# An audio tower on eight cores: keys and values apart, new orders of all engines, feed-forward steps of 1, 1 and 2 rows

**Profile.** One profiled execution on the slowest core, in us unless ns is written; L12 is line 12 of the kernel. 1 busy time (PEld: TensorE's weight loads), 2 busy tenths in 40 slices (PEclk: granted clock), 3 DMA queues, 4 the chain that ended last, 5 costly groups with the idle time before them and its releaser, 6 DMA issues.

```text
span 63.3 us, 1459 instructions; the slowest of 8 cores (61.9 to 63.3 us)
## 1 busy us (share of the span) xinstructions
PE 56.1 (89%) x431; PEld 37.1 (59%) x431; DVE 47.2 (75%) x228; ACT 31.4 (50%) x101; POOL 12.7 (20%) x25
## 2 busy tenths in 40 slices
PE   5999799799999989999999999997999999999000
PEld 3778688657688769966554665532643552658000
DVE  0095799949376998999799899985899767989200
ACT  2601372599999895499975577800485000000000
POOL 2030079650003538351200000000000000270000
PEclk9999999999999999999999999999999999999996
DMA  0788879100000000000000013320099898000310
GB/s 0 219 160 198 206 158 319 57 5 10 0 5 0 0 0 0 10 0 0 0 0 0 10 29 106 127 68 12 16 261 142 220 226 138 6 0 0 83 46 2
DMA packets 4269, 4.49 MB, mean 71 GB/s; under 512 B 633, under 2 KB 4134, under 8 KB 4262
## 3 DMA queue, kind: packets, MB, share of 16 engines
q1 hardware_dynamic: 3910, 4.13, 27.8%
q10 hardware_dynamic: 352, 0.27, 1.4%
HBM read 4.11 MB, written 0.29 MB: 69 GB/s over the span
## 4 chain that ended last, share of the span: by engine, by line
PE 36%; DMA 31%; DVE 12%; SPq 5%; issue 4%; ACT 3%; DVEq 0%
DMA cbc<-c_dram 15%; PE bank L463 10%; DMA c_dram<-cT 8%; DMA x_in<-in_x 8%; PE bank L419 7%; PE bank L477 5%; PE bank L401 4%; SPq L279 4%; PE bank L390 3%; PE bank L408 2%; DVE prod L936 2%; PE bank L314 2%; DVE prod L928 2%; DVE bn L747 2%; PE bank L392 1%
## 5 line engine op out<-in xcount | busy, mean ns | idle before, releaser
L463 PE MATMUL bank<-xT,w_sb 64*128 64x248 f32 (+1 forms) x96 | 15.2, 454 | 0.0
L615 ACT ACTIVATE hid<-bank,part 128x248 f32<-128x248 f32 (+1 forms) x26 | 12.7, 533 | 4.6 <-PE bank L463 4.5
L477 PE MATMUL bank<-hid,w_sb 128*64 128x248 f32 (+1 forms) x104 | 14.5, 425 | 0.1
L919 DVE TENSOR_SCALAR hid<-bank,part 128x248 f32<-128x248 f32 (+1 forms) x22 | 11.7, 561 | 0.8 <-PE bank L463 0.6
L641 POOL TENSOR_TENSOR rstd<-vin,half 124x2 f32<-124x2 f32 x12 | 8.4, 707 | 16.2 <-DVE vin L766 8.6
L477 PEld LDWEIGHTS bank<-hid,w_sb 128*64 128x64 f32 x104 | 7.0, 137 | 6.7 <-issue 2.5
L463 PEld LDWEIGHTS bank<-xT,w_sb 64*128 64x128 f32 x96 | 8.6, 186 | 3.3 <-issue 1.0
L314 PE MATMUL bank<-const-bfloat16-1.0 128*128 128x256 bf16 x46 | 8.6, 322 | 0.8 <-PEq L1037 0.8
L314 PEld LDWEIGHTS bank<-const-bfloat16-1.0 128*128 128x128 bf16 x46 | 5.2, 116 | 2.7 <-issue 1.1
L671 POOL TENSOR_TENSOR total<-acc,prod 128x248 f32<-128x248 f32 x2 | 1.5, 740 | 25.0 <-DVE acc L951 24.6
L928 DVE SCALAR_TENSOR_TENSOR prod<-bank,part,cbc 128x248 f32<-128x248 f32 (+1 forms) x9 | 5.0, 559 | 0.9 <-DMA cbc<-c_dram 0.4
(11 more groups left out here) (99 smaller groups left out, 74.9 us busy)
## 6 DMA issues: line engine op xcount, KB each, us to landing
cbc<-c_dram SPq DMA_DIRECT2D x8, 124.0 KB, 4.3
cbc<-c_dram SPq DMA_DIRECT2D x4, 248.0 KB, 5.1
w_sb<-in_w1T SPq DMA_DIRECT2D x4, 128.0 KB, 4.2
w_sb<-in_w2T SPq DMA_DIRECT2D x1, 512.0 KB, 5.1
x_in<-in_x SPq DMA_DIRECT2D x4, 125.0 KB, 4.9
out<-o SPq DMA_DIRECT2D x4, 56.0 KB
part<-in_by_part ACTq DMA_DIRECT2D x1, 206.0 KB, 2.9
rowp<-in_by_row SPq DMA_DIRECT2D x1, 116.5 KB, 5.3
```

The lines of the kernel that those rows point to most:

```text
L463: last = nc.tensor.matmul(product(name)[:, cols], w1_sb[half_rows(e2), slot, :], xT[s][half_rows(e2), :], start=True, stop=True)
L477: last = nc.tensor.matmul(ps[C * e2:C * e2 + C, 0:cols.stop - cols.start], w2_sb[:, 2 * pair + e2, k, :], hid[2 * (SLOTS * s + slot) + e2] ...
L615: last = nc.scalar.activation(hid[2 * (SLOTS * s + slot) + e2][:], product(name)[:, cols], ACT.Relu, bias=b1_sb[:, unit:unit + 1])
L919: last = nc.vector.tensor_scalar(hid[2 * (SLOTS * s + slot) + e2][:], product(name)[:, cols], b1_sb[:, unit:unit + 1], 0.0, ALU.add, ALU.max)
```

**Starting point.**

| what | value |
| --- | --- |
| time, median of 3 runs | 65.43 us (65.12 to 65.54) |
| profiled execution | 65.13 us |
| its span, slowest core | 63.3 us (cores 61.9 to 63.3) |
| TensorE matmuls busy | 56.1 us, 89% of the span |
| VectorE busy | 47.2 us, 75% |
| ScalarE busy | 31.4 us, 50% |
| GpSimd busy | 12.7 us, 20% |
| idle bf16 matmuls (line 314) | 46, mean 322 ns |
| chain that ended last | TensorE 36%, DMA 31%, VectorE 12%, SyncE's queue 5%, ScalarE 3% |
| broadcast of the gate's factors, 1-row step | 4 DMAs of 124 KB, median 4.3 us to landing |
| broadcast of the gate's factors, 2-row step | 4 DMAs of 248 KB, median 5.1 us to landing |

**Computes.**

```python
# x: (32, 250, 128); every row is independent
h = conv1d(sign(x), sign(kernel), VALID) + bias          # 3 taps, 128 -> 64 channels, 248 tokens
h = (h - moving_mean) * rsqrt(moving_var + 1e-3) + beta
# attention block on z = layernorm(h)
z = layernorm(z, ln1_g, ln1_b)
q, k, v = split(z @ qkv_w + qkv_b)
p = softmax(q @ k.T + bias_table[rel_idx]) * scale
h = h + layernorm((p @ v) @ proj_w + proj_b, ln2_g, ln2_b)
# feed-forward block: 8 experts, the two best are mixed
t = layernorm(h)
combine = top2_softmax(t @ Wg.T + bg)                    # (tokens, 8), two entries not zero
for e in range(8):                                       # every expert is computed for every token
    out += combine[:, e] * (relu(t @ W1[e].T + b1[e]) @ W2[e].T + b2[e])   # 64 -> 256 -> 64
h = h + out
```

**Patch.** Four things change together; the arithmetic stays.

1. The steps of the feed-forward part are 1, 1 and 2 rows instead of 1, 2 and 1. Row 3 alone (`DIRECT`) ends by the path in which the last pair is added inside TensorE's accumulation; row 2 gets the path with a sum of its own.
2. Keys and values of a row are two calls with banks of their own (before, both shared one bank per tile and one call).
3. All engine lists, the banks and the `warm` counts are new. VectorE gets evictions that were ScalarE's (some keys, values, one transposed probability tile, one transposed z), ScalarE gets more ReLUs (21 calls instead of 17, against VectorE's 11 instead of 15), and GpSimd gets `add_products(0)` and `add_products(5)`. Behind the first 24 idle matmuls 18 instead of 22 are left.
4. Rows are handled in the order 0, 2, 3, 1. All `comb_T` stand ahead of the first `weigh`, and the broadcasts are issued for step 2 first, then 0, then 1.

```diff
-STEP_ROWS = (1, 2, 1)
+STEP_ROWS = (1, 1, 2)
+DIRECT = (3,)
 BANKS = [
+    "qkvT zT0 k2_0 s5 v1_1 pT4 w1_5 xT3 w1_41 w1_36 cT0 w1_24 y8 w1_46 last2".split(),
+    "conv0 k0_0 s0 v3_1 k1_0 s3 xT0 w1_9 y1 w1_21 y5 out3".split(),
+    "inv zT2 k2_1 k3_0 s6 s2 pT2 gate0_0 w1_1 w1_34 w1_32 y2 w1_16 w1_28 out0".split(),
+    "kkW k0_1 s1 pT0 at0 at1 xT2 gate2_1 w1_38 w1_43 y10 w1_47 out2".split(),
+    "vW v0_1 zT3 zT1 v1_0 at3 w1_8 w1_44 gate1_1 cT1 y9 last1".split(),
+    "conv2 v0_0 s4 pT1 pT6 pT3 gate0_1 w1_12 w1_35 w1_37 cT2 gate1_0 last0 w1_17 w1_29 out1".split(),
+    "conv1 v2_0 k3_1 s7 pT5 w1_4 w1_13 gate2_0 w1_39 w1_42 y6 last3".split(),
+    "conv3 v2_1 v3_0 k1_1 pT7 at2 w1_0 w1_40 w1_45 w1_33 xT1 w1_25 y0 w1_20 y4".split(),
 ]
# SyncE
-combine_broadcast(0); combine_broadcast(1); combine_broadcast(2); store(0); store(2); store(1); store(3)
+combine_broadcast(2); combine_broadcast(0); combine_broadcast(1); store(0); store(2); store(1); store(3)
# TensorE
-def keys_values(b, warm=0):
-    banks = [free(f"kv{b}_{j}", warm if j == 0 else 0) for j in range(NJ)]
-    wait_drained(pe, "kkW")
-    pe.wait_ge(s_vw, 1)
...
+def keys(b, warm=0):
+    banks = [free(f"k{b}_{j}", warm if j == 0 else 0) for j in range(NJ)]
+    wait_drained(pe, "kkW")
+    wait_drained(pe, f"zT{b}")
+    for j in range(NJ):
+        fills(nc.tensor.matmul(banks[j][:, 0:T], kkW[half_rows(j), :], zT[b][half_rows(j), :],
+                               start=True, stop=True), f"k{b}_{j}")
+def values(b, warm=0):
+    banks = [free(f"v{b}_{j}", warm if j == 0 else 0) for j in range(NJ)]
+    pe.wait_ge(s_vw, 1)
+    wait_drained(pe, f"zT{b}")
+    for j in range(NJ):
+        fills(nc.tensor.matmul(banks[j][0:T, 0:2 * C], zT[b][half_rows(j), :],
+                               vW[half_rows(j), :, :].rearrange("p i c -> p (i c)"),
+                               start=True, stop=True), f"v{b}_{j}")
...
-attend(3); w1(2); w1(0); w1(4); x_T(1); w2(1); x_T(2); w1(6); w1(11); w1(13); gate(1); w1(12); x_T(3)
-comb_T(0); w2(0); w1(9); gate(2); w1(18); w1(22); comb_T(1); w1(10); w1(20); w2_last(0); w2(5); w2(2)
-comb_T(2); w1(14); w1(16); w1(8); w1(15); out_all(0); w2(4); w2_last(1); w2(9); w2(6); w2(8); w2_last(2)
-w2(10); w2_last(3); out_all(2); out_all(1); out_first(3); out_last(3)
+attend(3, warm=2); prob_T(3); prob_T(2); attend(2); x_T(0); attend(1); w1(2); gate(0); w1(4); w1(0); w1(6)
+x_T(3); x_T(2); w2(1); w1(20); gate(2); w1(17); w1(22); w1(19); w1(18); w1(16); w1(21); comb_T(2)
+comb_T(0); x_T(1); w2(2); gate(1); w1(12); w2(10); w2(6); comb_T(1); w2_last(0); w2(0); w2(8); w2(9)
+w1(8); w1(10); w1(23); w1(14); w2(5); w2(4); w2_last(2); w2_last(1); w2_last(3); out_all(0); out_all(2)
+out_first(3); out_all(1); out_last(3)
# VectorE
...
-gate_p1(2); relu(40); weigh(1); gate_p2(2); weigh(0); gate_parts(2); add_products(0); combine(2)
-weigh_last(0); weigh(2); add_products(1); add_last(0); relu(29); relu(33); relu(17); relu(30); finish(0)
-weigh(5); weigh(4); add_products(2); weigh_last(1); weigh(9); weigh(6); add_products(3); weigh(8)
-weigh_last(2); add_products(4); weigh(10); add_products(5); weigh_last(3); finish(2); finish(1)
-finish(3)
+gate_exp_sum(1); gate_p1(1); gate_p2(1); gate_parts(1); combine(1); weigh(2); weigh_last(0); weigh(0)
+weigh(1); weigh(8); add_products(1); add_last(0); weigh(10); relu(17); relu(20); weigh(9); weigh(6)
+add_products(4); weigh(5); weigh(4); add_products(2); add_products(3); weigh_last(2); weigh_last(1)
+add_last(2); weigh_last(3); finish_half(0); finish_half(2); finish(0); finish(2); finish_half(1)
+finish(1); finish(3)
# VectorE, new: evictions that ScalarE alone had
+def drain(name, dst, src, sign=1.0, add=0.0):
+    wait_filled(dve, name)
+    drains(nc.vector.tensor_scalar(dst, src, sign, add, ALU.mult, ALU.add), name)
+def finish_half(b):
+    wait_filled(dve, f"out{b}")
+    halves = product(f"out{b}")[0:T, 0:2 * NJ * C].rearrange("p (j i d) -> p j i d", j=NJ, i=2)
+    nc.vector.tensor_tensor(o_half[b][:], halves[:, :, 0, :], h2[b], ALU.add).then_inc(s_half[b], 1)
```

More of the change, by code:

```diff
@@ L45, with nth @@
 BANKS = [
[L46 to L54, removed]
-]
+    "qkvT zT0 k2_0 s5 v1_1 pT4 w1_5 xT3 w1_41 w1_36 cT0 w1_24 y8 w1_46 last2".split(),
[6 more added lines that the diff above has]
+    "conv3 v2_1 v3_0 k1_1 pT7 at2 w1_0 w1_40 w1_45 w1_33 xT1 w1_25 y0 w1_20 y4".split(),
+]
+ORDER = {
[19 rows of a table added]
+}
+def nth(kind, *key):
+    return ORDER[kind].split().index(".".join(str(k) for k in key)) + 1
 def in_bank(step):
@@ L162, in audio_tower @@
         o_sb = [sb(f"o{b}", [T, NJ, C]) for b in range(NB)]
-        o_half = [sb(f"o_half{b}", [T, NJ, C]) for b in range(ROWS_OF[-1][0])]
+        o_half = {b: sb(f"o_half{b}", [T, NJ, C]) for b in range(NB) if b not in DIRECT}
         gt, oh1, oh2, c1, c2, m8 = (
@@ L172, in audio_tower @@
         prod = [sb(f"prod{i}", [128, N[i // PAIRS]]) for i in range(STEPS * PAIRS)]
-        total = [sb(f"total{b}", [128, SEQ]) for b in range(ROWS_OF[-1][0])]
+        total = {b: sb(f"total{b}", [128, SEQ]) for b in range(NB) if b not in DIRECT}
         acc = [sb(f"acc{i}", [128, N[i // 2]]) for i in range(STEPS * 2)]
@@ L192, in audio_tower @@
         s_bns = sem("bn_shift_chain")
-        s_diag = sem("bn_diagonals_ready")
+        s_gain = sem("bn_gain_diagonal_ready")
+        s_shift = sem("bn_shift_diagonal_ready")
         s_ctr = [[sem(f"ln{i}_centred{b}") for b in range(NB)] for i in range(3)]
@@ L198, in audio_tower @@
         s_lnw = sem("ln_matrix_chain")
-        s_kk = sem("keys_ready")
         s_vw = sem("value_matrix_ready")
         s_sign = [sem(f"sign_ready{b}") for b in range(NB)]
[L202 to L205, removed]
+        s_st = sem("stats_ready")
+        s_ag = sem("moments_ready")
+        s_vin = sem("variance_ready")
+        s_pow = sem("rstd_ready")
         s_xn = sem("xn_ready")
@@ L223, in audio_tower @@
         s_acc = [sem(f"products_added{i}") for i in range(2 * STEPS)]
-        s_total = [sem(f"last_pair_added{b}") for b in range(ROWS_OF[-1][0])]
-        s_half = [sem(f"first_half_added{b}") for b in range(ROWS_OF[-1][0])]
+        s_total = {b: sem(f"last_pair_added{b}") for b in range(NB) if b not in DIRECT}
+        s_half = {b: sem(f"first_half_added{b}") for b in range(NB) if b not in DIRECT}
         s_out = sem("out_stored")
@@ L389, in keys_values @@
                 for j in range(NJ):
-                    nc.tensor.matmul(banks[j][:, 0:T], kkW[half_rows(j), :], zT[b][half_rows(j), :], start=True, stop=True)
-                for j in range(NJ):
-                    fills(nc.tensor.matmul(banks[j][0:T, 128:256], zT[b][half_rows(j), :],
+                    fills(nc.tensor.matmul(banks[j][0:T, 0:2 * C], zT[b][half_rows(j), :],
                                            vW[half_rows(j), :, :].rearrange("p i c -> p (i c)"),
-                                           start=True, stop=True), f"kv{b}_{j}")
+                                           start=True, stop=True), f"v{b}_{j}")
             def scores(b, warm=0):
                 banks = [free(f"s{NJ * b + j}", warm if j == 0 else 0) for j in range(NJ)]
-                pe.wait_ge(s_kk, b + 1)
+                for j in range(NJ):
+                    wait_drained(pe, f"k{b}_{j}")
                 for j in range(NJ):
@@ L405, in prob_T @@
                 ps = free(f"pT{i}", warm)
-                pe.wait_ge(s_exp, i + 1)
+                pe.wait_ge(s_exp, nth("exps", i))
                 for k in range(NJ):
@@ L426, in x_T @@
                 ps = free(f"xT{b}", warm)
-                pe.wait_ge(s_xn, b + 1)
+                pe.wait_ge(s_xn, nth("normalise_ffn", b))
                 for j in range(NJ):
@@ L520, in _ @@
             pe.wait_ge(s_chan, 16)
[L521 to L525, removed]
-            attend(3); w1(2); w1(0); w1(4); x_T(1); w2(1); x_T(2); w1(6); w1(11); w1(13); gate(1); w1(12); x_T(3)
-            comb_T(0); w2(0); w1(9); gate(2); w1(18); w1(22); comb_T(1); w1(10); w1(20); w2_last(0); w2(5); w2(2)
-            comb_T(2); w1(14); w1(16); w1(8); w1(15); out_all(0); w2(4); w2_last(1); w2(9); w2(6); w2(8); w2_last(2)
-            w2(10); w2_last(3); out_all(2); out_all(1); out_first(3); out_last(3)
+            qkv_weights(warm=1); conv(0); inv_rows(); shift(0); attn_weights(); value_weights(); conv(2, warm=6)
+            shift(2); conv(1); shift(1); conv(3, warm=6); shift(3); z_T(0); z_T(2, warm=3); keys(0); values(0)
+            values(2); keys(2); scores(0); z_T(3); scores(2); keys(3); values(3); z_T(1); prob_T(0); prob_T(1)
+            scores(3); keys(1); values(1); attend(0); prob_T(6); scores(1); prob_T(7); prob_T(5); prob_T(4)
+            attend(3, warm=2); prob_T(3); prob_T(2); attend(2); x_T(0); attend(1); w1(2); gate(0); w1(4); w1(0); w1(6)
[3 more added lines that the diff above has]
+            out_first(3); out_all(1); out_last(3)
         @block.scalar
@@ L544, in centre @@
             def centre(i, b, src):
```

(114 more changed lines are left out.)

60 lines of the change are left out of this document (20 added, 40 removed), and 19 rows, old and new, of the table ORDER.

**Estimate beforehand.** The prediction took TensorE's work from attention to the last output product as the bound. It summed 65.4 + 1.2 us, less a little for waits the old list had too, to 66.3 us, range 64.0 to 68.0 us.

**After the run.** Slower: a run takes 1.4% more time than it did.

| kernel | time, median | ratio to the kernel before |
| --- | --- | --- |
| before, same chip | 65.49 us (65.12 to 65.56) | 1 |
| changed | 66.84 us (66.26 to 67.61) | 1.0139 (1.0077 to 1.0202) |

The profiled execution of the changed kernel took 66.31 us, its slowest core 64.4 us. The median also holds two executions in which the clock of TensorE fell on two cores each; the ratio leaves them out, and 1.0139 x 65.4 us is 66.3 us.

What follows compares the result with a forecast made beforehand.

Steps and rivals of the forecast that it cites:

- The bound: From attention to the last output product, TensorE's work bounds the kernel; busy 7.92 of 8 us between 44 and 52 us.
- The gain in front: Before the first layer: keys not waiting for the value matrix, fewer idle matmuls, evictions moved to VectorE; wins 0.8 us.
- The transposes: comb_T(2) and comb_T(0), behind some 12 us of first-layer calls and other work, both come near 36.5 us.
- The first weighing: Needs the second half of step 0's factors, queued behind step 2's broadcast (four issues, 2.3 us); comes near 47.9 us.
- VectorE's list: Thirteen weighings, sums, two ReLU calls and finishes take about 12.3 us; last addition ends near 60.2 instead of 59.0 us.
- TensorE's waits: TensorE waits for drained banks before w1(8), has 9.6 us left behind that wait and isn't later than VectorE.
- The stores: At the kernel's end, four bunched stores cost no more than 0.3 us.
- The sum: Whole kernel: 65.4 + 1.2 us, less a little for waits the old list had too, gives 66.3 us.

**Why the total was right, and which terms were not.**

**The main cause.** In the changed kernel no gate-weighted product can be formed until the factors of step 0 have come back from DRAM, 12.3 us behind their transpose, in a queue with the double-sized broadcast of step 2. VectorE was idle for 6.75 us until 49.31 us, with its whole closing list of 12.50 us still ahead, and TensorE lost 1.85 and 1.22 us on banks that those weighings free. On the slowest cores the first weighing that wants the second half of step 0's factors runs at 49.31 us instead of 43.55 us, 5.8 us later: the write of the factors starts 3.05 us later, as both transposes come later in TensorE's list, and write to first use takes 2.7 us longer, behind the broadcast of step 2. Shown by taking the wait away: with the broadcasts fed from a parameter early, VectorE's last addition ended at 58.27 us (median of the cores) in the new order and at 58.24 us in the old one; with real factors it ended at 60.96 and 58.52 us. So the new order as a whole costs nothing by itself (0.4 us behind the start of the first layer, which it starts that much earlier), it exposes the arrival of the factors, worth 2.7 us; the old order, whose steps come in turn and whose first weighing ran at 41.0 us, exposed 0.3 us. In the total 1.3 us of this are hidden by a shorter tail behind VectorE's end.

**The bound.** The forecast held that TensorE's products bound both kernels and that only gaps and ends could move. The work did stay: TensorE's matmuls were busy 56.5 us against 56.1 us, and instructions of one kind took the same time. But TensorE did not bound the changed kernel throughout: between 44 and 52 us it was busy 6.15 of 8 us, against 7.92 before, and the chain that ended last ran through the factors' way to DRAM and back. With the factors early, the VectorE lists of both orders waited for TensorE and no longer for a DMA.

**The gain in front: right on the median core, not on the slowest.** It was put at 0.8 us by the start of the first layer. The median over the cores moved from 25.15 to 24.31 us, 0.84 us. But the cores spread over 1.3 us in the changed kernel (23.82 to 25.10), and the metric is the slowest: there it was 0.0 us.

**The transposes: nearly right.** Forecast near 36.5 us, measured 36.98 us on the slowest core, half a microsecond late because the gain in front was missing.

**The first weighing: 1.4 us too early in the forecast, the term that was too small.** The forecast was 47.9 us, by 9.1 us from write to first weighing as in the first step of the old kernel, plus four more issues of 0.58 us. Measured: 49.31 us on the slowest core, 47.6 to 49.3 us over the cores. The step was the right one, its size too small. Of the 1.4 us on the slowest core, 0.5 us is the later transpose, 0.5 us the way from the transpose to the start of the write (36.98 to 37.52 us), which the sum left out, and 0.4 us the queue: write to first weighing took 11.8 us, 2.7 us more than in the old kernel and not 2.3, mostly as the issues came every 0.65 us and one took 0.92 us.

**VectorE's list: right.** Forecast 12.3 us, measured 12.50 us, from 49.31 to 61.81 us. Its end was forecast at 60.2 us; the difference is the late start.

**TensorE's waits: one foreseen, one not.** The wait ahead of w1(8) was named and measured 1.85 us. A second one of 1.22 us ahead of w1(23), for the bank of a two-row product that is weighed sixth, was not seen. That TensorE would not be later than VectorE held but for 0.36 us, which VectorE waited for it at 57.31 us.

**The stores: wrong in sign.** Four stores bunched at the end were given up to 0.3 us more. What follows VectorE's last addition instead became shorter by about 1.3 us, from 3.6 to 4.3 us down to 2.6 to 2.7 us: in the old kernel 20 small packets of the slowest core's stores trailed some 1.5 us behind the rest. Why they trail is not settled. It isn't simply the early store of row 0: in an execution of the old order with the broadcasts read from a parameter right behind the loads, all eight cores had tails of 2.4 to 2.8 us with the same order of stores.

**The sum.** 66.3 us was forecast and 66.3 us measured (1.0139 x 65.4 us; 66.84 us is the median of all four executions), but by two errors that cancel: on the slowest core VectorE's end moved by 2.8 us and not by 1.2 us, and the tail behind it by -1.7 us (4.3 to 2.6 us) and not by up to +0.3 us. That the forecast met the total to 0.1 us is luck; that the late factors of step 0 make the kernel slower is what the forecast had reasoned out.

**What the forecast did not hold at all** is the clock. Its story was that step 0's factors wait behind step 2's, which suggests that swapping them would help. With the broadcasts issued for step 0 first, then 2, then 1, the kernel took 67.46 us, slower still: step 0's first weighing came at 45.6 us instead of 48.5 us (medians of the cores), but step 2's factors came last, TensorE's waits fell into one of 2.1 to 2.8 us on six cores, and on five of them its granted clock then fell to 0.50 (1.2 GHz) for some 3.5 us. The length of the wait alone does not tell who loses: the sixth waited 2.74 us and kept 1.00, and so did a core of the changed kernel that waited 2.21 us. With 20 idle matmuls in that wait the clock stayed at 1.00 and the time was 66.23 us, the same as without the swap. The changed kernel as it is seems to run the same risk: in two of its four executions two cores each had mean clocks of 0.966 to 0.969, like the five cores after the swap (0.962 to 0.974). No profile shows where they lost it, so that its own waits are the cause is not shown. The Trainium skill, TensorE: Matmul & The Clock Gate, section Part 1: The HAM clock gate, says that "the default state is throttled, and activity releases the throttle"; the core that waited 2.51 us agrees, with 1.00 granted before the wait, 0.50 behind it and 0.99 again between 57 and 58 us; the two cores that kept 1.00 through 2.74 and 2.21 us show no such fall.

**What to carry to other kernels.**

When a stage waits for data that go out to DRAM and back, write down for each step when the data leave, how many bytes stand ahead of them in the queue, and how much work is still behind their first use: here a way out and back of ten to twelve us was all but hidden as long as the steps took turns, and cost 2.7 us once all first uses were put behind all transposes. Taking the wait away in both orders (same transfers, other source, weights loaded first) separates the order from the arrival in two runs. Before closing a gap on TensorE by reordering, see whether the remaining waits merge: two waits, of 1.2 to 2.2 us and of 1.22 us, kept the clock on all eight cores in the profile, and one of 2.1 to 2.8 us was followed by half the clock on five of six.

**What the runs showed of the hardware that was not expected.**

- The same broadcasts, with the same row lengths and the same 64 partitions, ran far slower from rows of the W1 parameter than from the small DRAM tensor. GB/s in 40 slices of the span, the changed kernel first, then core 7 of the one with early factors from W1; 124 KB transfers took 13.0 us to land instead of 4.3 us (all twelve were issued in one go, so part of this is queueing). Why is not shown; the rows of W1 lie 8 KB apart, those of the small tensor follow each other:

```profile
GB/s 0 223 151 71 184 237 238 189 15 0 0 0 0 5 0 0 0 0 15 0 0 0 0 10 5 70 248 208 250 181 4 121 177 17 0 0 10 0 91 67
```

```profile
GB/s 0 173 191 123 176 210 255 244 5 51 68 40 51 70 55 78 80 57 104 65 82 65 78 84 69 99 68 78 42 15 0 0 0 0 0 0 11 0 123 44
```

- In the profile of the kernel before all eight cores ran float32 matmuls almost without a gap from 12 to 58 us at a granted clock of 1.00.
- One core kept its clock through a wait of 2.74 us, and five others were granted half of it behind waits of 2.1 to 2.8 us, in one execution. In the changed kernel core 7 kept it through 2.21 us:

```profile
49.82 1.94 PE L497 MATMUL bank<-xT,w_sb 64*128 64x248 f32 x16 [2.21 <-DVE prod L996]
```

- The tail behind the last addition differs by 1.3 us between two kernels that store the same bytes; on the slowest core of the longer one 20 packets trail.
